# Compressed interaction network: one transposition per gathered tile instead of one per block

## The edit

Each gathered tile is transposed once, as it was gathered, in five transposes: four of 128 x 128 ahead of the layer-0 contraction, and one of 128 x 112 behind it (`turn_tile`, `turn_last`). Their 624 rows (39 fields x 16 dimensions, of 128 samples) are copied to SBUF and stored to DRAM in four DMAs per tile, with rows of 128 values where there were rows of 512. The threefold rows of a block, formerly the result of the four transposes, are an eighth set of `x_shift` loads with a step of 0, which ScalarE copies into the PSUM bank (`repeat_x`) after slot 3 of layer 2. `emb_rep` remains for block 0 alone. The layer-0 products of VectorE stand after slots 6, 8, 9 and 9 of layer 2, not 5, 6, 8 and 9, and the gathers of a tile begin two GpSimd slots later. The prologue is rearranged to match (not shown).

```diff
 GATHERS = (12, 12, 11, 4)
-EARLY_GATHERS = (18, 6, 15)
-SCR = 4
+EARLY_GATHERS = (16, 8, 15)
+SCR = 2
 XC = 2
+TURN = P // DIM
+TURNS = -(-FIELDS // TURN)
+LAST_ROWS = (FIELDS - (TURNS - 1) * TURN) * DIM
+FILES = 4
+REPEAT_AFTER = 3
+EARLY_REPEAT_AFTER = 3
+BEGIN_AFTER = 3
...
-READ_X_AFTER = 5
-EMB_AFTER = 5
...
+READ_X_AFTER = 3
+READ_LAST_X_AFTER = 6
...
-FIRST_AFTER = (5, 6, 8, 9)
+FIRST_AFTER = (6, 8, 9, 9)
...
-        x_scratch = nc.dram_tensor("x_scratch", (SCR, XROWS, COLS), F32)
+        x_scratch = nc.dram_tensor("x_scratch", (SCR, XROWS * DIM, P), F32)
...
-        emb = sb("emb", [P, FIELDS * DIM])
-        emb_rep = sb("emb_rep", [P, DIM, ROWS0])
+        emb_turn = sb("emb_turn", [P, FIELDS * DIM + TURNS * P])
+        emb = emb_turn[:, 0:FIELDS * DIM]
+        x_t = emb_turn[:, FIELDS * DIM:FIELDS * DIM + TURNS * P]
         ident = sb("ident", [P, P])
-        x_t = sb("x_t", [ROWS0, COLS])
-        x_shift = sb("x_shift", [P, K0, COLS], F32R)
+        x_shift = sb("x_shift", [P, K0 + 1, COLS], F32R)
...
-        x_rep = ps("x_rep", [ROWS0, COLS])
+        turned = ps("turned", [P, COLS])
...
+        x_first_rep = acc[0:ROWS0, 1, :]
+        x_rep = turned[0:ROWS0, :]
...
-            def write_x(m, r):
-
-                slot = r % SCR
-                sp.wait_ge(x_t_ready, m + 1)
-
-
-                sp.dma_start(x_scratch.ap()[slot, 0:FIELDS, :],
-                             x_t[0:ROWS0:DELTAS, :]).then_inc(scratch_written, 16)
-                sp.dma_start(x_scratch.ap()[slot, FIELDS:XROWS, :],
-                             x_t[0:(XROWS - FIELDS) * DELTAS:DELTAS, :]).then_inc(scratch_written, 16)
-                sp.wait_ge(scratch_written, m * 32 + 32)
+            def write_x(t, r):
+
+                rows = x_scratch.ap()[r // BPT % SCR, :, :]
+
+                def file(first, turn, turns, n):
+                    first, n_all = first * DIM, turns * n
+                    sp.dma_start(rows[first:first + n_all, :].rearrange("(c p) b -> p c b", c=turns),
+                                 x_t[0:n, turn * P:(turn + turns) * P].rearrange("p (c b) -> p c b", c=turns)
+                                 ).then_inc(scratch_written, 16)
+
+                whole = (XROWS - FIELDS) // TURN
+                sp.wait_ge(x_t_ready, t * 2 + 1)
+                file(0, 0, TURNS - 1, P)
+                file(FIELDS, 0, whole, P)
+                file(FIELDS + whole * TURN, whole, 1, (XROWS - FIELDS - whole * TURN) * DIM)
+                sp.wait_ge(x_t_ready, t * 2 + 2)
+                file((TURNS - 1) * TURN, TURNS - 1, 1, LAST_ROWS)
+                sp.wait_ge(scratch_written, t * (16 * FILES) + 16 * FILES)
+
+            def row_of(r, field):
+                return ((r // BPT % SCR) * XROWS + field) * (DIM * P) + r % BPT * COLS
 
             def load_shift(m, r):
 
-                slot = r % SCR
                 if r >= 2:
 
                     wait_multiplied(sp, 0, m - 1, SLOTS[0] - 1)
-                for k in range(K0):
-
-                    src = bass.AP(tensor=x_scratch, offset=(slot * XROWS + k * DELTAS) * COLS,
-                                  ap=[[COLS, FIELDS], [COLS, DELTAS], [1, COLS]])
+                for k in range(K0 + 1):
+
+                    src = bass.AP(tensor=x_scratch, offset=row_of(r, k * DELTAS if k < K0 else 0),
+                                  ap=[[DIM * P, FIELDS], [DIM * P if k < K0 else 0, DELTAS], [1, COLS]])
                     sp.dma_start(x_shift[0:ROWS0, k, :].bitcast(F32), src).then_inc(shift_loaded, 16)
...
+                if r % BPT == 2 and r < BLOCKS - BPT:
+                    write_x(t + 1, r + BPT)
                 if r < BLOCKS - 2:
-                    write_x(n + 2, r + 2)
                     load_shift(n + 2, r + 2)
...
-                    pool.wait_ge(emb_copied, t)
+                    pool.wait_ge(transposed, t * 2)
+                if isinstance(t, int) and t == 1:
+                    pool.wait_ge(emb_repeated, 1)
+                    pool.wait_ge(emb_wrapped, 2 * DELTAS)
                 pool.sem_inc(gathers_begun, 1)
...
-                    if i == 1 and todo and r % BPT == 2:
+                    if i == BEGIN_AFTER and todo and r % BPT == 2:
                         begin_gathers(t + 2)
-                    for _ in range((2 if i >= 1 else 0) if r == 1 else (1 if i >= 2 else 0)):
+                    first = BEGIN_AFTER if r % BPT == 2 else 1 if r == 1 else 2
+                    for _ in range((2 if r == 1 else 1) if i >= first else 0):
...
-            def copy_emb(t):
-
-                act.wait_ge(gathered, (t + 1) * (16 * FIELDS))
-                if not (isinstance(t, int) and t == 0):
-                    act.wait_ge(transposed, t * BPT)
-                src = emb[:, :].rearrange("p (f d) -> p d f", d=DIM).unsqueeze(3).to_broadcast([P, DIM, FIELDS, DELTAS])
-                dst = emb_rep[:, :, :].rearrange("p d (f j) -> p d f j", j=DELTAS)
-                nc.scalar.activation(dst, src, ACT.Copy).then_inc(emb_copied, 1)
-
-            def read_x(m, r):
-
-                act.wait_ge(transposed, m + 1)
-                if r >= 1:
-                    act.wait_ge(scratch_written, m * 32)
-                nc.scalar.activation(x_t[:, :], x_rep[:, :], ACT.Copy).then_inc(x_t_ready, 1)
+            def read_x(t):
+
+                act.wait_ge(transposed, t * 2 + 1)
+                act.wait_ge(scratch_written, t * (16 * FILES))
+                nc.scalar.activation(x_t[:, 0:COLS], turned[:, :], ACT.Copy).then_inc(x_t_ready, 1)
+
+            def read_last_x(t):
+
+                act.wait_ge(transposed, t * 2 + 2)
+                nc.scalar.activation(x_t[0:LAST_ROWS, COLS:COLS + P], turned[0:LAST_ROWS, 0:P],
+                                     ACT.Copy).then_inc(x_t_ready, 1)
+
+            def repeat_x(m, r):
+
+                act.wait_ge(shift_loaded, m * (16 * (K0 + 1)))
+                if r == 1:
+                    act.wait_ge(x_t_ready, 2)
+                else:
+                    wait_multiplied(act, 0, m - 1, SLOTS[0] - 1)
+                nc.scalar.activation(x_rep, x_shift[0:ROWS0, K0, :].bitcast(F32), ACT.Copy).then_inc(x_repeated, 1)
...
-                    if i == READ_X_AFTER and r < BLOCKS - 2:
-                        read_x(n + 2, r + 2)
+                    if i == READ_X_AFTER and r % BPT == 2 and r < BLOCKS - BPT:
+                        read_x(t + 1)
                     for part in range(NG + 1):
                         if i == READ0_AFTER[part] and r < BLOCKS - 1:
                             read_group(0, n + 1, r + 1, part)
+                    if i == READ_LAST_X_AFTER and r % BPT == 2 and r < BLOCKS - BPT:
+                        read_last_x(t + 1)
 
                 def after_slot_of_layer2(i):
-                    if i == EMB_AFTER and r % BPT == 1 and r < BLOCKS - BPT:
-                        copy_emb(t + 1)
+                    if i == REPEAT_AFTER and r < BLOCKS - 2:
+                        repeat_x(n + 2, r + 2)
...
-                        dve.wait_ge(shift_loaded, m * (16 * K0))
+                        dve.wait_ge(shift_loaded, m * (16 * (K0 + 1)))
+                        dve.wait_ge(x_repeated, m + 1)
                     dve.wait_ge(first_used, m * SLOTS[0] + (i + 1 - SLOTS[0]))
                     shift = x_shift[0:ROWS0, k:k + n, :].bitcast(F32)
-                if i == 0:
-                    dve.wait_ge(transposed, m + 1)
+                if r == 0 and i == 0:
+                    dve.wait_ge(x_repeated, 1)
+                repeated = x_first_rep if r == 0 else x_rep
                 nc.vector.tensor_tensor(
                     prod[0:ROWS0, i, 0:n, :],
-                    x_rep[:, :].unsqueeze(1).to_broadcast([ROWS0, n, COLS]),
+                    repeated.unsqueeze(1).to_broadcast([ROWS0, n, COLS]),
                     shift, ALU.mult).then_inc(first_ready, 1)
...
-            def transpose_block(m, r, t):
-
-                if r == 0:
-                    pe.wait_ge(first_emb_copied, 1)
-                else:
-                    pe.wait_ge(emb_copied, t + 1)
-                if r >= 1:
-
-                    wait_multiplied(pe, 0, m - 1, SLOTS[0] - 1)
-                    pe.wait_ge(x_t_ready, m)
-                for d in range(DB):
-                    last = nc.tensor.transpose(x_rep[:, d * P:(d + 1) * P], emb_rep[:, (r % BPT) * DB + d, :],
+            def turn_tile(t):
+
+                pe.wait_ge(gathered, (t + 1) * (16 * FIELDS))
+                for c in range(TURNS - 1):
+                    last = nc.tensor.transpose(turned[:, c * P:(c + 1) * P], emb_turn[:, c * P:(c + 1) * P],
                                                ident[:, :])
                 last.then_inc(transposed, 1)
+
+            def turn_last(t):
+
+                pe.wait_ge(x_t_ready, t * 2 + 1)
+                first = (TURNS - 1) * P
+                nc.tensor.transpose(turned[0:LAST_ROWS, 0:P], emb_turn[:, first:first + LAST_ROWS],
```

(82 more changed lines are left out.)

## The program it belongs to

```python
def _L0_rec_ref(x, W0, W1, W2, b0, b1, b2):        # x: 2048 x 39 fields x 16, float32
    h, outs = x, []
    for i, S in enumerate([128, 128, 128]):
        Wr = Ws[i].reshape(39, h.shape[1], S)
        out = relu(einsum('bfd,bgd,fgs->bsd', x, h, Wr) + bs[i][None, :, None])
        if i != 2:
            h, direct = out[:, :64], out[:, 64:]
        else:
            direct = out
        outs.append(direct)
    return sum(concatenate(outs, axis=1), axis=-1)
e = stack([tbl_f[ids[:, f]] for f in range(39)], axis=1)
z = _L0_rec_ref(e, W0, W1, W2, b0, b1, b2)
h = maximum(concatenate([z, dense_ctx], axis=1) @ W_top1 + b_top1, 0)
h = maximum(h @ W_top2 + b_top2, 0)
y = h @ W_top3
```

## The kernel as it stood

| | us |
|---|---|
| kernel, median of 3 runs | 2496.87 |
| profiled execution, its own time | 2496.56 |
| its span | 2494.7 |
| TensorE busy | 2397.2 (96%) |
| VectorE busy | 2265.1 (91%) |
| ScalarE busy | 1775.6 (71%) |
| GpSimd busy | 1968.5 (79%) |
| from 1000 to 1600 us: TensorE busy | 599.36 of 600 |
| from 1000 to 1600 us: VectorE busy | 575.98 of 600 |
| from 1000 to 1600 us: ScalarE busy | 447.61 of 600 |
| ScalarE's copy of one tile to `emb_rep` (128 x 1872), mean | 1.77 |

### Its profile

The page is one execution under the profiler, slowest core; times in us unless marked ns, Lnnn a source line. Parts: engine busy times, 40 slices in busy tenths (PEclk is TensorE's granted clock), DMA queues, the critical chain, the costliest instruction groups (busy, mean ns, idle before and its releaser), DMA issues.

```text
span 2494.7 us, 32447 instructions
## 1 busy us (share of the span) xinstructions
PE 2397.2 (96%) x8188; PEld 1521.5 (61%) x8188; DVE 2265.1 (91%) x2500; ACT 1775.6 (71%) x2445; POOL 1968.5 (79%) x1207
## 2 busy tenths in 40 slices
PE   0599999999999999999999999999999999999999
PEld 0356666666666666666666666666666666666666
DVE  0579999999999999999999999999999999999984
ACT  1567777777777777777777777777777677777764
POOL 6769798787979878797887878798787888866560
PEclk9799999999999999999999999999999999999999
DMA  2545544454544545455454545444454544544330
GB/s 63 146 107 128 129 124 126 119 138 114 127 127 121 128 119 132 117 123 134 121 128 119 134 117 124 131 121 127 119 133 117 124 131 115 128 122 124 90 94 11
DMA packets 194592, 296.36 MB, mean 119 GB/s; under 512 B 41315, under 2 KB 55907, under 8 KB 194382
## 3 DMA queue, kind: packets, MB, share of 16 engines
q1 hardware_dynamic: 174582, 290.81, 42.6%
q0 software_dynamic: 19968, 5.15, 3.3%
q10 hardware_dynamic: 8, 0.01, 0.0%
HBM read 285.98 MB, written 9.84 MB: 119 GB/s over the span
## 4 chain that ended last, share of the span: by engine, by line
PE 69%; POOL 13%; issue 8%; DVE 6%; ACT 3%; DMA 1%; SPq 0%; DVEq 0%; ACTq 0%; POOLq 0%
PE acc L998 65%; POOL p_lo L486 8%; POOL emb L475 6%; DVE prod L829 3%; ACT hid L564 2%; DVE d_lo L840 1%; DVE prod L809 1%; PE x_rep L976 1%; ACT p_hi L594 1%; ACT direct L577 0%; DVE stage L835 0%; PE hid L1047 0%; ACT d_hi L602 0%; PE acc L1063 0%; PE hid L1048 0%
## 5 line engine op out<-in xcount | busy, mean ns | idle before, releaser
L486 POOL TENSOR_TENSOR p_lo<-prod,p_hi 128x1024 fp32r<-128x1024 f32 x576 | 1368.2, 2388 | 298.4 <-ACT p_hi L594 292.8
L829 DVE TENSOR_TENSOR prod<-hid,x_copy 128x1024 f32<-128x1024 f32 x1024 | 1226.6, 1214 | 28.2 <-POOL p_lo L486 9.6
L998 PE MATMUL acc<-prod,w_sb 128*128 128x512 f32 (+1 forms) x2688 | 1229.0, 593 | 1.0 <-ACT direct L577 1.0
L998 PEld LDWEIGHTS acc<-prod,w_sb 128*128 128x128 f32 (+1 forms) x2688 | 504.3, 189 | 464.5 <-issue 425.8
L564 ACT ACTIVATE hid<-acc,b_sb 32x512 f32<-32x512 f32 x1024 | 659.7, 644 | 153.3 <-DVE prod L829 110.2
L475 POOL DMA_INDIRECT emb<-tbl_in,ids_tile x624 | 597.4, 957 | 159.2 <-issue 139.0
L594 ACT ACTIVATE p_hi<-prod 128x1024 fp32r<-128x1024 f32 x576 | 608.0, 1056 | 125.3 <-DVE prod L829 120.7
L998 PE MATMUL acc<-p_hi,w_hi 128*128 128x512 f32 x1152 | 555.2, 482 | 19.1 <-ACT direct L577 11.2
L602 ACT ACTIVATE d_hi<-stage 128x512 fp32r<-128x512 f32 x512 | 305.2, 596 | 252.0 <-DVE stage L835 246.9
L998 PE MATMUL acc<-p_hi,w_lo 128*128 128x512 f32 x1152 | 452.4, 393 | 0.0
L840 DVE TENSOR_TENSOR d_lo<-stage,d_hi 128x512 fp32r<-128x512 f32 x512 | 350.1, 684 | 79.5 <-ACT d_hi L602 79.3
(11 more groups left out here) (67 smaller groups left out, 723.8 us busy)
## 6 DMA issues: line engine op xcount, KB each, us to landing
x_copy<-x_scratch SPq DMA_DIRECT2D x1280, 128.0 KB, 3.5
x_shift<-x_scratch SPq DMA_DIRECT2D x441, 234.0 KB
emb<-tbl_in,ids_tile POOLq DMA_INDIRECT x624
x_scratch<-x_t SPq DMA_DIRECT2D x64, 78.0 KB
x_scratch<-x_t SPq DMA_DIRECT2D x64, 40.0 KB
z_scratch<-z SPq DMA_DIRECT2D x32, 64.0 KB
x_copy<-w_split_in SPq DMA_DIRECT2D x1, 1664.0 KB
x_copy<-z_scratch SPq DMA_DIRECT2D x2, 768.0 KB, 5.9
```

The lines of the kernel that those rows point to most:

```text
L486: nc.gpsimd.tensor_tensor(p_lo[:, at, :, :], prod[:, pos, :, :], p_hi[:, at, :, :].bitcast(F32), ALU.subtract).then_inc(lo_ready, 1)
L829: nc.vector.tensor_tensor(prod[:, slot, :, :], left.unsqueeze(1).to_broadcast([P, PAIR, COLS]), x_copy[:, r % XC, pair * PAIR:(pair + 1) * ...
L998: return nc.tensor.matmul(bank, w, rhs, start=first, stop=last)
```

## Expected

TensorE was taken as the bound from about 202 to 2388 us, at 36.34 us a block. 2496.9 us less 18 for transposes and 2 at the start gave 2477 us, with 2464 to 2493 us 8 times in 10.

## Measured

Run time went up by 4.4%.

The kernel after took 2605.35 us (median of 4 runs, 2602.97 to 2610.94), the kernel before 2497.36 us in the runs beside it: a ratio of 1.0436, with an interval of 1.0422 to 1.045. The change made the kernel slower by 108 us.

A forecast was written before the change was run, and what follows sets the result against it.

The forecast's parts named there:

- 18 us net: Bound stretch: 59 blocks lose 59 x 0.44 = 26 us of transposes, 15 tiles get back 8 us, all on the path.
- 1.21 us: A tile on TensorE alone: four blocks' transposes out, five put in, 4 x 0.44 - 0.55 us shorter.
- A gain of 1 to 2 us: At the start: block 2's shifted loads no longer wait for its own transpose, copy and store; 2 us entered the sum.
- The tight chain once a tile: Transposes, two copies, last store, eight loads: first issue about 1048.3 us, ScalarE asks near 1056.2 us, stall about 2 us.
- an eighth load makes 9.8 us, so they land near 1058.1 us: Each tile's chain: seven loads took 8.6 us, eight take 9.8 us from an issue at about 1048.3 us.
- TensorE's lead: Once a tile: the lead swallows ScalarE's stall of about 2 us, since the next tile rounds three blocks without it.
- The rival of the forecast: Stall of 4 to 5 us, VectorE nearly full; TensorE loses 3 us a tile, about 2522 us; slower given 0.14.

## Looking back

### Why the prediction was wrong

I forecast 2477 us; 2605.35 us were measured. The main cause of the loss is that the 2 KB pieces that the loads of a block read from DRAM came to lie 8 KB apart, in a kernel where a tight chain waits for these loads once a tile. By points:

**What bounds the kernel, and what the transposes are worth.** The forecast took TensorE as the bound of the kernel before from 202 to 2388 us, and the transposes taken out as 18 us net. The bound was read rightly for that kernel. The value showed only with everything else out of the way, and at half its size: with field rows 10 KB apart in DRAM and the loads of each tile's first block freed from the stores, the kernel took 2486.55 us, 10.1 us less than before. A usual tile became 0.84 us shorter, not 1.21 us. 14 x 0.84 = 11.8 us, less 2.0 us more in gaps. Why 480 products took 0.4 us longer without the transposes between the blocks is open.

**The start.** A gain of 1 to 2 us was allowed, since the shifted loads of the third block would no longer wait for that block's own transpose. The transposes of the second tile began at 162.35 us before, at 163.6 us in that last run, and about 171 us in the kernel after. Nothing was gained, and the kernel after lost 8.4 us.

**The tight chain once a tile.** The forecast named it: transposes, two copies, a last store, then eight loads, which ScalarE waits for in its own order. It put the first issue 8.3 us after the transposes and ScalarE's arrival 16.2 us after it; 8.8 and 17.2 us were measured. With those loads issued ahead of the stores and read from the tile before, the time fell from 2605.35 to 2515.05 us, so the place was right too.

**The step that failed: "an eighth load makes 9.8 us, so they land near 1058.1 us".** The forecast had the eight loads land 9.8 us after their first issue and ScalarE stall for 2 us. They took 15.06 us, and the stall was 6.7 us in that tile and 7.2 us on average. I scaled the 8.6 us of seven loads by 8/7, from a layout that the change itself gives up. The number of loads was not the trouble: with the fields 10 KB apart the eight took 10.7 us, and without the eighth the seven took 13.1 us at 8 KB. Before, the 39 rows of a block lie 2 KB apart, packed. After, a field has all 16 dimensions of 128 samples, and the 2 KB that a block reads from it lie 8 KB from those of the next field. The diff has this in one index, `field * (DIM * P)`, and the forecast spoke only of how many loads and stores there are and when they are issued.

The main cause of the 108 us is that distance of 8 KB, and it needs the chain to cost so much. With 2 KB of padding behind each field (and the stores in eight pieces for four), the kernel after took 2497.99 us, 107 us less. The kernel before, with nothing but its rows set 8 KB apart, took 2575.72 us, 78 us more. Without the chain the distance costs far less: with the loads freed from the stores the kernel after took 2515.05 us at 8 KB and 2486.55 us at 10 KB, 28 us apart and not 107 us. The cost of a MB in time of the 16 DMA engines goes with it in each run:

| kernel | rows apart | us per MB | time, us |
|---|---|---|---|
| before | 2 KB | 3.65 | 2497 |
| before, rows moved apart | 8 KB | 4.18 | 2575.72 |
| after | 8 KB | 4.38 | 2605.35 |
| after, loads freed from the stores | 8 KB | 4.36 | 2515.05 |
| after, no eighth load | 8 KB | 4.34 | 2560.92 |
| after, padded | 10 KB | 3.60 | 2497.99 |
| after, padded and freed | 10 KB | 3.61 | 2486.55 |

The column "rows apart" is the step of the shifted loads. The loads of copied rows read one row for 32 partitions and then the row four further on, so their step is four times as long: 8 KB before, 32 KB and 40 KB after. No run separates the two kinds of loads.

It isn't distance as such, nor the size of the area that is read, since both are larger at 10 KB than at 8 KB. Nor is every power of two slow, as 2 KB is one too. The Trainium skill, "DMA: Bandwidth & Descriptors", in the section on latency and other measured facts, tells of copies that lose bandwidth where the rows in HBM lie a large power of two apart (207 GB/s at 512 KiB, 103 GB/s at 4 MiB, in pieces of 16 KiB), and get it back with some KiB of padding; it calls the aliasing of memory channels behind it an inference. The runs here agree on the padding, and show the loss at a distance far below those, 8 KB, with pieces of 2 KB. They don't show its mechanism.

**Why a stall of 7 us cost 7 us.** The forecast expected TensorE's lead to swallow the stall over three blocks without one. But a lead is won back only by the engine that fills it. VectorE works about 140 us of a tile that could be 144 us long, so it makes up 4 us and not the 11 us that it waited: 8.4 us a tile behind ScalarE, 2.8 us for copied rows. This is worked out from busy times and waits; no run gave VectorE less to do. The rival of the forecast, a stall of 4 to 5 us that a nearly full VectorE can't make up, had the right mechanism, and its price was low: 3 us a tile, 45 us in all, against 7.3 us in the tile that was read (152.70 us where it had been 145.40), and 94 us over 14 tiles. The padded kernel shows the small case: it still waits about 3 us a tile, and cutting the chain there as well took it from 2497.99 to 2486.55 us. So the chain alone, at 10 KB, costs 11 us and eats the 10 us that the transposes give, and the padded kernel takes the same time as the kernel before.

**The eighth load.** The forecast counted the eighth load, 15 MB over the run, only in the landing time. Without it the kernel after took 2560.92 us, 44 us less, more than the 30 us that a landing 2 us earlier in 15 tiles makes. ScalarE's waits for these loads fell by 41 us over the run, so nearly all of it lies there; why they fell by more than 2 us a tile was not isolated.

### What to carry to other kernels

Where a change moves a DRAM scratch to another layout, work out the distance between the pieces that one DMA reads, before and after, and don't take a landing time from the old layout. Where packed rows come to lie a larger power of two apart, as here 8 KB after 2 KB, pad the distance and time both. Before a stall is called absorbed, find the engine that must refill the lead and subtract its busy time from the length of the period: that is, by the busy times here, all it can make up. An engine that waits for a load in its own order hands the wait to all that comes behind it, so a fresh load of the same step is best waited for as late in that order as its user can bear. No run here moved that wait.

### What the runs showed of the hardware

- With rows of 2 KB that lie 8 KB apart in DRAM, the queue that stores and loads them took 4.18 us of 16 engines a MB against 3.65 us packed, in two kernels alike but for this. At 10 KB apart it was 3.60 us, against 4.38 us at 8 KB, in the kernel after (with the stores in eight pieces for four).
- The gathers run beside these loads, and their time changes with the distance too. Their queue moves the same 5.15 MB in 19968 packets in all runs, but its share is 3.3% of 2494.7 us = 82 us before, 4.8% of 2574.9 us = 124 us with rows 8 KB apart, 120 us in the kernel after and 2.4% of 2491.1 us = 60 us padded. Why it is less padded than before is open.
- Stores in rows of 512 B in place of 2 KB, 16 x 59 x 16 = 15104 packets of the 193572, show no price that stands out: the padded kernel keeps them, and has the cheapest MB of all.
